# Division head by head in attention, output bias on TensorE, a quarter of the second norm on ScalarE, fp16 ranks

## What was changed

In attention, tile 38 of each head from the second on now carries the division of the head before it: a reciprocal of the 128x16 sums in place, and a product of 128 by 16 by 8 elements into `att`, which is now kept across the blocks. The experts' block divides the last head alone and waits for `att_ready` once. The output bias is a second product of one row of ones with `bo_row`, summed in PSUM; the statistics read PSUM, and ScalarE's first normalisation reads PSUM too. In the second norm ScalarE makes the last tile of each chunk of four, from a shift that VectorE computes first. The ranks' products read fp16 copies of the triangle, the ones and the choices. `ys` lives in `att` and `aT_buf`. Hunks that only follow from these (names of semaphores, the form of `ys`) are left out.

```diff
--- before.py
+++ after.py
@@ -74,7 +74,7 @@
 SPLIT, SPLIT_FIRST, HI_BY_ACT = (0, 2, 4, 6, 8, 10, 12, 14), (6, 8, 12), (4, 10)
 SPLIT_RING = 4
 PSCALE, VSCALE = 2.0 ** 7, 2.0 ** 5
-COPY_AT = 5
+COPY_AT, SUM_AT = 5, 38
 
 MAX_LEAD = 2
 MAX_AT = {(h, kt * NC): (h + 1) * NT + kt + MAX_LEAD for h in range(1, H - 1) for kt in range(NT) if h < H - 2 or kt < NT - MAX_LEAD}
@@ -159,6 +159,7 @@
             x=sb("x", [P, NT, E]),
             woT=sb("woT", [P, E]), gateT=sb("gateT", [P, NX]), bo_row=sb("bo_row", [P, E]),
             U=sb("U", [P, NT, H, VR]),
+            att=sb("att", [P, NT, E]),
             wgT_hi=sb("wgT_hi", [P, NX * FT, P], F16), wgT_lo=sb("wgT_lo", [P, NX * FT, P], F16),
             wuT_hi=sb("wuT_hi", [P, NX * FT, P], F16), wuT_lo=sb("wuT_lo", [P, NX * FT, P], F16),
             wdT_hi=sb("wdT_hi", [P, NX * FT, P], F16), wdT_lo=sb("wdT_lo", [P, NX * FT, P], F16),
@@ -358,7 +359,7 @@
 def attention(nc, sb, ps, sem, keep, attn, W_gate, W_up, W_down, shift_rows):
 
 
-    ident, U = (keep[n] for n in ("ident", "U"))
+    ident, U, att = (keep[n] for n in ("ident", "U", "att"))
     q_hi, q_lo, kT, V = (attn[n] for n in ("q_hi", "q_lo", "kT", "V"))
     taps_all, cb_all, vpad, vsplit = (attn[n] for n in ("taps_all", "cb_all", "vpad", "vsplit"))
     kc_hi, kc_lo, pair_dif = (attn[n] for n in ("kc_hi", "kc_lo", "pair_dif"))
@@ -789,6 +791,13 @@
                 nc.vector.tensor_tensor(probs[:, (h * NT + kt) % PRING, c, :], score_bank(h, s),
                                         shift[:, par, c, :], ALU.add).then_inc(sub_done, 1)
 
+            def weights_sum(h):
+
+                dve.wait_ge(U_ready, h + 1)
+                nc.vector.reciprocal(U[:, :, h, DH], U[:, :, h, DH]).then_inc(head_step, 1)
+                dve.wait_ge(head_step, h + 1)
+                nc.vector.tensor_tensor(att[:, :, h * DH:(h + 1) * DH], U[:, :, h, 0:DH], U[:, :, h, DH:DH + 1].broadcast_to([P, NT, DH]), ALU.mult)
+
             def copy_pv(h):
 
                 dve.wait_ge(pv_done, (h + 1) * PVS)
@@ -802,6 +811,8 @@
                     subtract(h, par, s)
                     if s == COPY_AT and h:
                         copy_pv(h - 1)
+                    if s == SUM_AT and h:
+                        weights_sum(h - 1)
                     if (h, s - MAX_AFTER) in MAX_AT:
                         maximum(MAX_AT[h, s - MAX_AFTER])
                     if s - 2 * PREP_LAG in PREP_AT and last:
@@ -822,9 +833,8 @@
 
 
     ident, onesf, x, U = keep["ident"], keep["onesf"], keep["x"], keep["U"]
-    rec = sb("rec", [P, NT, H])
-    att_buf = sb("att_buf", [P, max(2 * S, RT * E)])
-    att, aT = att_buf[:, 0:S].rearrange("p (t d) -> p t d", d=E), att_buf[:, S:2 * S]
+    att, aT_buf = keep["att"], sb("aT_buf", [P, max(S, (RT - NT) * E)])
+    aT = aT_buf[:, 0:S]
     st, mean = sb("st3", [P, NT, 6]), sb("mean3", [P, NT])
     scratch = [sb(f"scratch3{i}", [P, NT]) for i in range(3)]
     var, lnv, rstd, newt = (sb(n + "3", [P, NT]) for n in ("var", "lnv", "rstd", "newt"))
@@ -840,6 +850,7 @@
     hots = sb("hots", [P, 2, NT, NX])
 
     tri, thresholds, earlier, slots = sb("tri", [P, P]), sb("thresholds", [P, NX]), sb("earlier", [P, NX, NX]), sb("slots", [P, NSLOT])
+    tri16, ones16, both16 = sb("tri16", [P, P], F16), sb("ones16", [P, P], F16), sb("both16", [P, ST, NX], F16)
     both, position = sb("both", [P, ST, NX]), sb("position", [P, ST, NX])
     counts, tiles, base = (sb(n, [P, NX]) for n in ("counts", "tiles", "base"))
     grid, slot_grid = sb("grid", [P, NX, NX]), sb("slot_grid", [P, NSLOT, NX])
@@ -868,7 +878,8 @@
     bank = [ps(f"ebank{i}", [P, BANK]) for i in range(8)]
 
     dve_step, act_step = sem("dve_step3"), sem("act_step3")
-    att_ready, aT_done, aT_ready, proj_done, proj_read = (sem(n) for n in ("att_ready", "aT_done", "aT_ready", "proj_done", "proj_read"))
+    att_ready, aT_done, aT_ready, proj_done = (sem(n) for n in ("att_ready", "aT_done", "aT_ready", "proj_done"))
+    h2_shift_ready, h2_act_ready = sem("h2_shift_ready"), sem("h2_act_ready")
     var_ready, rstd0_ready = sem("var_ready3"), sem("rstd0_ready3")
     shift3_ready, norm_ready = sem("shift3_ready"), sem("norm_ready")
     h2_ready, h2T_done, h2_hi_ready, h2T_ready, h2_lo_ready = (
@@ -996,6 +1011,10 @@
                     nc.gpsimd.iota(rows[:, k, :, E], pattern=[[2, ST]], base=k, channel_multiplier=2 * ST,
                                    allow_small_or_imprecise_dtypes=True).then_inc(tables_ready, 1)
 
+                nc.gpsimd.memset(ones16[:, :], 1.0).then_inc(tables_ready, 1)
+                pool.wait_ge(tables_ready, 7)
+                nc.gpsimd.tensor_scalar(tri16[:, :], tri[:, :], 1.0, 0.0, ALU.mult, ALU.add).then_inc(tables_ready, 1)
+
             def scatter_tokens(i):
 
                 t, k = divmod(i, 2)
@@ -1048,10 +1067,18 @@
 
             act.wait_ge(shift3_ready, 1)
             for t in range(NT):
-                nc.scalar.activation(att[:, t, :], att[:, t, :], ACT.Identity, bias=shift3[:, t:t + 1],
+                nc.scalar.activation(att[:, t, :], bank[4 + t // TPC][:, t % TPC * E:(t % TPC + 1) * E], ACT.Identity, bias=shift3[:, t:t + 1],
                                      scale=rstd[:, t:t + 1]).then_inc(norm_ready, 1)
             rstd_guess(1)
-            for c in range(NC):
+            act.wait_ge(h2_shift_ready, 1)
+            for c in range(NC + 1):
+                if c < NC:
+                    t = c * TPC + TPC - 1
+                    nc.scalar.activation(h2[:, t, :], x[:, t, :], ACT.Identity, bias=shift3[:, t:t + 1],
+                                         scale=rstd[:, t:t + 1]).then_inc(h2_act_ready, 1)
+                if c == 0:
+                    continue
+                c = c - 1
                 cols = slice(c * BANK, (c + 1) * BANK)
                 act.wait_ge(h2T_done, c + 1)
                 nc.scalar.activation(h2_hi[:, cols], bank[4 + c % 2][:, :], ACT.Copy).then_inc(h2_hi_ready, 1)
@@ -1184,17 +1211,13 @@
                 link(nc.vector.tensor_tensor(rstd[:, :], rstd[:, :], newt[:, :], ALU.mult))
 
 
-            for c in range(NC):
-                ts = slice(c * TPC, (c + 1) * TPC)
-                link(nc.vector.reciprocal(rec[:, ts, :], U[:, ts, :, DH]))
-                nc.vector.tensor_tensor(att[:, ts, :].rearrange("p t (h d) -> p t h d", d=DH), U[:, ts, :, 0:DH],
-                                        rec[:, ts, :, None].broadcast_to([P, TPC, H, DH]), ALU.mult).then_inc(att_ready, 1)
+            link(nc.vector.reciprocal(U[:, :, H - 1, DH], U[:, :, H - 1, DH]))
+            nc.vector.tensor_tensor(att[:, :, (H - 1) * DH:H * DH], U[:, :, H - 1, 0:DH], U[:, :, H - 1, DH:DH + 1].broadcast_to([P, NT, DH]),
+                                    ALU.mult).then_inc(att_ready, 1)
             for c in range(NC):
                 dve.wait_ge(proj_done, c + 1)
-                nc.vector.tensor_tensor(att[:, c * TPC:(c + 1) * TPC, :], bank[4 + c][:, :].rearrange("p (t c) -> p t c", t=TPC),
-                                        keep["bo_row"][:, None, :].broadcast_to([P, TPC, E]), ALU.add).then_inc(proj_read, 1)
-                dve.wait_ge(proj_read, c + 1)
-                last = chunk_statistics(att, c)
+                for j in range(TPC):
+                    last = nc.vector.bn_stats(st[:, c * TPC + j, :], bank[4 + c][:, j * E:(j + 1) * E])
             mean_and_rstd(last, 0)
             nc.vector.scalar_tensor_tensor(shift3[:, :], mean[:, :], -1.0, rstd[:, :], ALU.mult, ALU.mult).then_inc(shift3_ready, 1)
             for c in range(NC):
@@ -1203,7 +1226,8 @@
                 link(nc.vector.tensor_tensor(x[:, ts, :], x[:, ts, :], att[:, ts, :], ALU.add))
                 last = chunk_statistics(x, c)
             mean_and_rstd(last, 1)
-            for t in range(NT):
+            nc.vector.scalar_tensor_tensor(shift3[:, :], mean[:, :], -1.0, rstd[:, :], ALU.mult, ALU.mult).then_inc(h2_shift_ready, 1)
+            for t in (t for t in range(NT) if t % TPC != TPC - 1):
                 nc.vector.tensor_scalar(h2[:, t, :], x[:, t, :], mean[:, t:t + 1], rstd[:, t:t + 1],
                                         ALU.subtract, ALU.mult).then_inc(h2_ready, 1)
             for c in range(NC):
@@ -1271,7 +1295,7 @@
                     link(nc.vector.tensor_tensor(coef[:, :, :], tmp[:, :, :], coef[:, :, :], ALU.add))
                     for k in range(2):
                         link(nc.vector.tensor_scalar(rows[:, k, :, E + 1], plan[:, NT - ST:NT, k], 1.0 / (PLAN * WSCALE), None, ALU.mult))
-                    nc.vector.tensor_tensor(both[:, :, :], hots[:, 0, NT - ST:NT, :], hots[:, 1, NT - ST:NT, :], ALU.add).then_inc(both_ready, 1)
+                    nc.vector.tensor_tensor(both16[:, :, :], hots[:, 0, NT - ST:NT, :], hots[:, 1, NT - ST:NT, :], ALU.add).then_inc(both_ready, 1)
 
 
             def positions():
@@ -1444,9 +1468,9 @@
 
         @block.tensor
         def _(pe):
+            pe.wait_ge(att_ready, 1)
             for c in range(NC + 1):
```

(27 more changed lines are left out.)

## What the kernel has to compute

```python
def attn(query):                                   # 1 x 2048 x 128
    Q, K, V = query @ Wq.T + bq, query @ Wk.T + bk, query @ Wv.T + bv      # split into 16 heads
    scores = einsum(Q, K) / sqrt(8)                # 16 x 2048 x 2048
    scores = conv1d(scores, conv_w, heads as channels, 3 taps along keys) + conv_b
    out = softmax(scores) @ V                      # 2048 x 128
    return out @ Wo.T + bo

def ffn(x):
    pi = sinkhorn(-(x @ gate_W.T), 20 iterations)  # 2048 x 8
    top_idx = top_k(pi, 2)
    y[e] = (silu(x @ W_gate[e].T) * (x @ W_up[e].T)) @ W_down[e].T         # 512 hidden
    return sum over k of y[top_idx[:, k]] * pi[:, k]

x = x + layernorm(attn(layernorm(x)))
x = x + layernorm(ffn(layernorm(x)))
```

## Baseline

| | before |
|---|---|
| median of three runs | 1438.16 us |
| profiled execution, its own time | 1435.6 us |
| its span | 1433.7 us |
| granted TensorE clock, mean | 0.966 |
| TensorE busy | 1318.8 us (92%) |
| VectorE busy | 1158.2 us (81%) |
| ScalarE busy | 1039.1 us (72%) |
| GpSimd busy | 1018.3 us (71%) |

### One profiled run, no edit

The page is one execution under the profiler, slowest core; times in us unless marked ns, Lnnn a source line. Parts: engine busy times, 40 slices in busy tenths (PEclk is TensorE's granted clock), DMA queues, the critical chain, the costliest instruction groups (busy, mean ns, idle before and its releaser), DMA issues. The chain is left out here.

```text
span 1433.7 us, 21921 instructions
## 1 busy us (share of the span) xinstructions
PE 1318.8 (92%) x8029; PEld 626.6 (44%) x8029; DVE 1158.2 (81%) x2087; ACT 1039.1 (72%) x1162; POOL 1018.3 (71%) x516
## 2 busy tenths in 40 slices
PE   6899999999999999999999999999999949954993
PEld 3333444444444444444444444444444435633772
DVE  5788888888888888888888888888887776872554
ACT  5776888887888888888888888878876735522653
POOL 2955888989898989898989889898861003463332
PEclk9999999999999999999999999999999968976996
DMA  1030303030313221222303030303202040003002
GB/s 42 1 74 15 75 16 81 16 74 15 74 27 63 45 52 43 47 49 41 74 16 74 21 76 16 74 15 74 74 15 96 30 71 1 1 27 99 21 18 73
DMA packets 41257, 65.25 MB, mean 46 GB/s; under 512 B 14376, under 2 KB 24882, under 8 KB 37568
## 3 DMA queue, kind: packets, MB, share of 16 engines
q0 software_dynamic: 6016, 32.54, 10.7%
q1 hardware_dynamic: 35136, 31.31, 9.4%
HBM read 27.60 MB, written 7.79 MB: 25 GB/s over the span
## 5 line engine op out<-in xcount | busy, mean ns | idle before, releaser
L789 DVE TENSOR_TENSOR probs<-score_pv_ps,shift 128x512 f32<-128x512 f32 x1024 | 665.0, 686 | 145.7 <-PE score_pv_ps L636 145.6
L744 ACT ACTIVATE probs<-probs,cb_all 128x1024 f32<-128x1024 f32 x512 | 585.4, 1146 | 153.1 <-DVE probs L789 150.4
L634 PE MATMUL score_pv_ps<-q_hi,kc_hi 128*128 128x512 f16 x1024 | 389.5, 380 | 1.7 <-DVE probs L789 0.9
L635 PE MATMUL score_pv_ps<-q_lo,kc_hi 128*128 128x512 f16 x1024 | 388.1, 379 | 0.0
L636 PE MATMUL score_pv_ps<-q_hi,kc_lo 128*128 128x512 f16 x1024 | 388.1, 379 | 0.0
L772 DVE CUSTOM_DVE_ANT_0 dif_abs<-max_ps,dif_abs 128x1024 f32<-128x1024 f32 x248 | 301.2, 1215 | 0.2 <-ACT dif_abs L707 0.2
L707 ACT ACTIVATE dif_abs<-max_ps 128x1024 f32<-128x1024 f32 x248 | 251.8, 1015 | 61.0 <-PE max_ps L592 57.0
L527 POOL TENSOR_TENSOR wdT_lo<-probs,wdT_hi 128x2048 f16<-128x2048 f32 x58 | 237.9, 4102 | 68.4 <-ACT wdT_hi L719 65.9
L527 POOL TENSOR_TENSOR wuT_lo<-probs,wuT_hi 128x2048 f16<-128x2048 f32 x57 | 233.9, 4104 | 4.8
L634 PEld LDWEIGHTS score_pv_ps<-q_hi,kc_hi 128*128 128x128 f16 x1024 | 99.6, 97 | 175.1 <-issue 45.8
L636 PEld LDWEIGHTS score_pv_ps<-q_hi,kc_lo 128*128 128x128 f16 x1024 | 100.2, 98 | 120.9
(11 more groups left out here) (284 smaller groups left out, 1521.7 us busy)
## 6 DMA issues: line engine op xcount, KB each, us to landing
kc_scratch<-kc_scratch POOLq DMA_DIRECT2D x28, 1024.0 KB, 7.4
shift<-shift_rows SPq DMA_DIRECT2D x60, 256.0 KB, 4.1
sorted_rows<-fill SPq DMA_DIRECT2D x1, 2470.0 KB, 16.9
xs<-sorted_rows SPq DMA_DIRECT2D x9, 260.0 KB, 5.2
kc_scratch<-L_ffn_W_down SPq DMA_DIRECT2D x2, 1024.0 KB, 5.5
y_late<-token_rows SPq DMA_DIRECT2D x2, 768.0 KB, 5.3
x<-L_attn_query SPq DMA_DIRECT2D x4, 256.0 KB, 4.1
shift_rows<-negmax SPq DMA_DIRECT2D x60, 2.0 KB, 1.5
```

Of the source, the lines that this page charges most:

```text
L634: nc.tensor.matmul(dst, kc_hi[:, h % 3, ks], q_hi[:, qs], start=True, stop=False)
L635: nc.tensor.matmul(dst, kc_hi[:, h % 3, ks], q_lo[:, qs], start=False, stop=False)
L744: nc.scalar.activation(two, two, ACT.Exp, bias=cb_all[:, 0, h:h + 1], scale=1.0 / SQD).then_inc(exp_done, 1)
L789: nc.vector.tensor_tensor(probs[:, (h * NT + kt) % PRING, c, :], score_bank(h, s), shift[:, par, c, :], ALU.add).then_inc(sub_done, 1)
```

## On the chip

Run time went up by 1.4%.

The changed kernel takes 1455.97 us (median of four runs, 1454.07 to 1458.64) where the kernel before takes 1436.58 us on the same count (1433.38 to 1438.98). The ratio is 1.0143, with an interval from 1.0127 to 1.0160. The profiled execution has a span of 1453.6 us, 19.9 us more than before.

What follows compares the result with a forecast made beforehand. It took TensorE to bound attention, a VectorE-TensorE-ScalarE chain the stretch to the experts, and GpSimd's scatter the time from the ranks on. Terms +0.3 +1.4 -2.6, about -1 us, gave 1437 us, 8 in 10 between 1430 and 1443.

Steps and rivals of the forecast that it cites:

- 1.4 us on the first: Between attention and experts: first statistics end 1.4 us later, extra bias products set against an earlier start and shorter VectorE chunks.
- 0.3 on the second: Attention: reciprocal and product in fifteen heads cost 0 to 1 us, entered as 0.3 in the sum.
- the sixteen extra fp32 products: Bias products in TensorE's sequence before the statistics: one chunk at half clock and three at full add 4.3 us.
- a burst of about 0.6 us a head: Attention, VectorE: reciprocal 0.26 us and product 0.42, about 0.6 with overlap; next maximum about 0.2 us late, still in time.
- The prediction's way to a slower end: Attention: fifteen VectorE bursts each make TensorE stand 0.65 us, 10 us in all, 1448 us; chance of slower 0.08.
- the quarter of this norm that moved to ScalarE: Second norm: ScalarE's share buys nothing, since the products behind it run without a gap at half clock.
- the 3.6 us of the ranks' products: Ranks before the scatter: thirteen fp16 products need about 1.0 us, not 3.6 as fp32; the 2.6 us saved arrive whole.

## Looking back

### Why the prediction was wrong

I forecast 1437 us and no change, with a range from 1430 to 1443; the kernel takes 1455.97. The main cause is the output bias on TensorE: with products of one row among products of 128 rows, the stretch from the end of attention to the first norm's statistics grew by 15.8 us. The second cause is the division inside attention, whose product waits for GpSimd, 9.5 us. The prediction looked at the right stretches, but put 1.4 us on the first and 0.3 on the second, because it had neither of the two mechanisms.

**Main cause: the output bias on TensorE.** The prediction priced the sixteen extra fp32 products at the pace of the projections before them, 1.7 us for four at half clock and 0.9 at full, with three groups of four at full clock, and put the end of the first statistics 1.4 us later. It came 15.8 us later. The step that failed is that pace, and with it the clock it took for granted. The bias products have one row and the projections 128, and at each change between the two the weight load starts only after a gap of 0.22 us: 0.72 us a product, projections too, where 0.43 is the pace at half clock. And the granted clock stayed at half, 1.2 GHz, through 26.4 us in which the records show TensorE at work without a pause; before the change it rose at about 1159 us, some 5.5 us after TensorE began. With 128 rows in each bias product (a tile of 1/128 against the bias in all partitions), and nothing else changed, the kernel took 1440.64 us and the sequence 10.8 us; with the bias alone put back on VectorE it took 1440.27 us and the sequence 7.2 us. The number of products, on which the prediction had spent its argument, is the smaller matter, and there its price was near: 3.6 us more of TensorE's sequence (the prediction had 4.3; its own prices give 4.4) and 2.1 us more of the stretch from VectorE's first instruction to the end of the statistics, 12.4 against 10.3.

The sequence takes 15.6 us more with one row than with 128, 26.4 against 10.8, and this splits into two parts, by an estimate from the rows. Some thirty changes of height, from one row to 128 or back, at 0.3 us are about 9 us. With the one-row products in fours, so that the height changes eight times, four products took 2.00 us where four without a change take 1.7, which is again 0.3 us a change, and the kernel took 1450.07 us. The other part, about 6 us, is the clock: at half clock and without any such gap the 32 products and 16 transposes would take about 17 us, by 0.43 and 0.21 each, against the 10.8 measured where the clock rose. On the exposed loads the Trainium skill, page "TensorEngine Tiling (Array Packing)", section "Key Properties", says that a change of tiling mode drains TensorE. The gaps of 0.22 us before each weight load would fit a drain; that one row counts as another mode is my inference, and no run here shows it.

On the clock the Trainium skill, page "TensorE: Matmul & The Clock Gate", section "What's actually happening", says that a monitor sets it by how busy TensorE has been. The busy share of the records does not tell the two kernels apart here: TensorE was busy 8.00 us of 8 at clock 0.50 with one-row products, and 2.00 of 2 with 128 rows, both in the window in which the clock rose (0.66 on average) and in the next one, at 1.00. With the one-row products in fours, only one gap was left in four products, and the clock stayed at 0.50 all the same, which speaks against the gaps. But no run has one without the other, so it stays open whether the one-row products or the gaps hold the clock down.

**The division inside attention.** The prediction found room on VectorE for a burst of about 0.6 us a head, ahead of a subtraction before which VectorE idled 0.39 us, and counted 0 to 1 us in all. Such room exists: with the division eight tiles later, at the same place in the pattern of eight tiles but with GpSimd idle, a head takes 67.52 us as before, and the kernel took 1446.36 us. The step that failed is the duration, which was read off VectorE's rows without a look at GpSimd; TensorE's products for the next maximum, which were to find it done, waited 0.15 us for it in head 1 and 0.32 in head 14. The prediction took the product for 256 elements and 0.42 us; it has 128 and takes 0.29 us alone, but 0.87 to 0.89 in thirteen heads and 3.46 in one, since it waits for GpSimd's running instruction. That is 0.50 us a head thirteen times and 3.07 us once, 9.5 us. The Trainium skill, page "SBUF — State Buffer", section "Who interferes with whom", says that a VectorE instruction with two SBUF inputs contends with a GpSimd instruction that reads SBUF, and calls the shared port pair behind this an exclusive lock. The trace agrees: in all fourteen heads where GpSimd was running, the product ended 0.14 to 0.16 us after GpSimd's instruction did. The same section of the Trainium skill says that with at most one SBUF input, outside the two-port modes, there is no contention; the reciprocal, with one input, took 0.25 us beside the same GpSimd instruction.

The prediction's way to a slower end had the fifteen bursts make TensorE stand for 0.65 us each, 10 us in all. That is the size of the loss in attention by luck: the mechanism was another, 0.50 us in thirteen heads and 3.07 in one, and the larger part of the loss, the bias, was missing from it.

**The second norm.** Forecast: the quarter of this norm that moved to ScalarE buys nothing, as TensorE runs without a gap behind it at half clock. From VectorE's first normalised tile to the scaled logits it is 11.3 us before and after (1177.14 to 1188.48, and 1202.11 to 1213.40). This held.

**The ranks.** Forecast: with fp16 copies the 3.6 us of the ranks' products become 1.0, and 2.6 arrive at the scatter. They became 0.66, and 2.2 arrived (7.87 us from the sum of the choices to the first scatter, then 5.68). The rest was lost when an instruction of 0.22 us came to lie beside GpSimd's subtraction and took 0.96. The term was right in kind and 0.4 us too large.

**Not foreseen:** 2.0 us less between the first scatter and the end. In some 20 us at the start of the slots the granted clock was 0.97 where it was 0.85 (1332 to 1352 us, and 1310 to 1330 before). This is no effect of the change that a reader should count on: the time from the first scatter to the end is 167.3 us before and 165.3 after, but 167.3 again with only the division moved, 167.1 with 128-row bias products, and 165.3 with the bias on VectorE and the division moved, though none of these edits acts there. What moves it stays open.

With both costs taken out, the bias back on VectorE and the division at tile 46, the kernel took 1428.99 us, 0.5% under the kernel before, which is the gain that the two costs hid.

### What to carry to other kernels

Price a product on TensorE by the shape of its neighbours, not by its count: a one-row bias product between products of 128 rows cost 0.3 us at each change and the clock besides (26.4 us for the sequence), while the same sum with 128 rows took 10.8 us, against 7.2 without it. Price an instruction of VectorE with two SBUF inputs by what GpSimd runs at that moment; a place that has room by VectorE's timeline alone has to be free in GpSimd's too, and a move by eight tiles was worth 9.6 us. When an argument puts several small terms on rows of one kind of instruction, ask of each whether those rows have its shape and its company.

### What the runs showed of the hardware

- Alternating a product of one row with one of 128 rows in fp32 costs 0.3 us at each change at half clock: 0.72 us a product alternating, 2.00 us for four in a row between changes, 1.7 for four without a change.
- The granted clock can stay at half under unbroken work: 26.4 us of such products and transposes at 0.50 to 0.52, with the records showing TensorE busy throughout, while the same count with 128 rows was at full clock within 4 us of TensorE's start.
- A 128x128 VectorE product with both inputs in SBUF takes 0.29 us, or until GpSimd's running instruction ends and 0.15 us more, in fourteen heads of fourteen: up to 3.46 us beside a GpSimd instruction of 4.1 us. A reciprocal with one input takes 0.25 us beside the same instruction.
- VectorE's own slack hid part of this wait: 0.25 us of reciprocal and 0.88 of product cost a head 0.50 us, and 0.25 with 0.29 cost nothing.
